# The next heads' 16 maxima tiles spread over the 20 exponential tiles of a block, in a decoder's second layer

## The diff under test

The condition on where a maxima tile follows a score tile is another. Before, maxima tile n followed score tile n for n = 0 to 15, and score tiles 16 to 19 had none. Now the score tiles 0, 5, 10 and 15 have none, and each of the other sixteen is followed by one, so that maxima tile 15 follows score tile 19, the last, ahead of the two sets of products that end the block. The two waits that belong to maxima tiles 0 and 1 move with them. VectorE, ScalarE and the queue of transfers have the same instructions in the same order.

```diff
-                            if g < G - 1 and n < NM:
-                                if n == 0:
+
+                            m = n - 1 - n // 5
+                            if g < G - 1 and n % 5 >= 1:
+                                if m == 0:
                                     there = s * 16 + 16
                                     pe.compute_val(there)
                                     pe.wait_ge(keys_in, there)
-                                if n == 1 and g >= 1:
+                                if m == 1 and g >= 1:
                                     pe.wait_ge(o_norm, g)
-                                maximum(n, GH * (g + 1), (s + count) & 1, (s + count) * NM + (n + M0 - 1))
+                                maximum(m, GH * (g + 1), (s + count) & 1, (s + count) * NM + (m + M0 - 1))
```

## The computation

```python
def _L0_xattn_ref(Q, K, V, mask, W_Q, W_K, W_V, W_O):
    q = _split_heads(Q @ W_Q.T)
    k = _split_heads(K @ W_K.T)
    v = _split_heads(V @ W_V.T)
    scores = jnp.einsum('bhqd,bhkd->bhqk', q, k) / jnp.sqrt(jnp.float32(DK))
    scores = jnp.where(mask == 0, -jnp.inf, scores)
    weights = jax.nn.softmax(scores, axis=-1)
    attn = jnp.einsum('bhqk,bhkd->bhqd', weights, v)
...
x = x + _L0_xattn_ref(_layernorm(x, axis=-1), ctx_1024, ctx_1024, mask_Bx1xSxS2_ik0, ...)
```

## Baseline

| what | value |
|---|---|
| median of 3 runs | 1177.82 us (1175.87 to 1179.1) |
| the profiled execution | 1178.6 us, span 1176.8 us |
| TensorE busy over the span | 918.1 us (78%) |
| VectorE busy over the span | 663.1 us (56%) |
| ScalarE busy over the span | 547.5 us (47%) |
| 345 to 690 us, the passes over the blocks: TensorE, VectorE, ScalarE busy | 317.5, 202.1, 188.5 us of 345 |
| granted TensorE clock in that stretch | 0.96 |

### One profiled run, no edit

How to read it: one execution, slowest core, us unless ns; L and a number is a source line. 1 busy time by engine, 2 the same in 40 slices (tenths; PEclk the granted TensorE clock), 3 DMA queues, 4 the chain that set the end, 5 groups by cost and what they waited for, 6 DMA issues and landing times. The chain is left out here.

```text
span 1176.8 us, 19822 instructions
## 1 busy us (share of the span) xinstructions
PE 918.1 (78%) x6162; PEld 504.1 (43%) x6222; DVE 663.1 (56%) x1729; ACT 547.5 (47%) x929; POOL 180.7 (15%) x105
## 2 busy tenths in 40 slices
PE   5568999836679889889889954686599999996622
PEld 2353443334442222233223222364357777776402
DVE  7777885246656567567567136444454444444387
ACT  3666566625566445455455643323334444442231
POOL 9869882040000000000000010000000000000000
PEclk8868999967689989999999996787799999998755
DMA  3766544035665445455454300001000000000000
GB/s 112 182 154 198 165 142 134 2 117 200 244 216 160 134 128 158 131 142 153 130 150 114 96 19 1 9 1 34 1 1 1 1 0 0 0 0 1 0 30 18
DMA packets 90866, 102.33 MB, mean 87 GB/s; under 512 B 35624, under 2 KB 60140, under 8 KB 90284
## 3 DMA queue, kind: packets, MB, share of 16 engines
q1 hardware_dynamic: 89992, 101.26, 30.2%
q10 hardware_dynamic: 804, 0.20, 0.1%
HBM read 90.27 MB, written 10.96 MB: 86 GB/s over the span
## 5 line engine op out<-in xcount | busy, mean ns | idle before, releaser
L1120 DVE CUSTOM_DVE_ANT_0 bank<-bank,x_bias,x_top 128x640 f32<-128x640 f32 x256 | 213.0, 890 | 88.4 <-PE bank L1261 88.1
L1081 ACT ACTIVATE x_work<-bank 128x512 f32<-128x512 f32 x320 | 183.2, 599 | 133.8 <-PE bank L1362 116.3
L723 POOL TENSOR_SCALAR r_zero<-r_raw 128x1024 bf16<-128x1024 int32 (+1 forms) x56 | 139.2, 2500 | 20.0 <-DMA r_raw<-in_mask_Bx1xSxS_ik 13.1
L1360 PE MATMUL bank<-x_q_aug,x_keys_x 96*128 96x512 bf16 x320 | 128.4, 401 | 12.2 <-DMA x_q_aug<-x_top_rows 8.1
L1362 PE MATMUL bank<-x_bias_T,ident_b 128*128 128x512 bf16 x292 | 116.9, 400 | 0.0
L1259 PE MATMUL bank<-x_keys_m,x_q_aug 96*128 x256 | 106.4, 417 | 8.4 <-DVE x_top L1120 3.5
L408 ACT ACTIVATE a_work<-bank 128x512 f32<-128x512 f32 (+3 forms) x192 | 85.3, 495 | 49.6 <-PE bank L650 40.6
L2052 PE MATMUL bank<-Z,d_pT 128*128 128x128 f32 x816 | 100.1, 277 | 0.0
L2028 PE MATMUL bank<-ZT,d_yq 128*128 128x512 f32 (+1 forms) x208 | 94.9, 592 | 2.4 <-DVE d_top L1915 1.3
L2052 PEld LDWEIGHTS bank<-Z,d_pT 128*128 128x128 f32 x816 | 96.1, 194 | 0.0
L1948 DVE CUSTOM_DVE_ANT_0 d_scores<-bank,d_zero 128x1024 f32<-128x1024 f32 (+1 forms) x49 | 54.4, 1111 | 66.5 <-PE bank L2028 66.5
(11 more groups left out here) (368 smaller groups left out, 1392.6 us busy)
## 6 DMA issues: line engine op xcount, KB each, us to landing
r_raw<-in_mask_Bx1xSxS_ik SPq DMA_DIRECT2D x48, 512.0 KB, 3.7
x_bias_T<-scr_bias SPq DMA_DIRECT2D x80, 256.0 KB, 2.6
x_bias<-scr_mask SPq DMA_DIRECT2D x56, 320.0 KB, 3.2
x_raw<-in_mask_Bx1xSxS_ik SPq DMA_DIRECT2D x3, 2560.0 KB, 10.9
x_keys_x<-scr_k SPq DMA_DIRECT2D x80, 48.0 KB, 1.9
scr_k<-x_k_kept SPq DMA_DIRECT2D x14, 240.0 KB, 2.3
x_keys_m<-scr_k SPq DMA_DIRECT2D x14, 240.0 KB, 2.7
Z<-in_ctx SPq DMA_DIRECT2D x5, 640.0 KB
```

The source lines that it names most:

```text
L723: nc.gpsimd.tensor_scalar(self.zero[:, slot, 0:b - a], self.raw[:, n % 3, 0:b - a], 0.0, None, ALU.is_equal).then_inc(self.marked, 1)
L1081: nc.scalar.activation(probs[:, n % 8, :], bank[:, 1 + n % 3, :], ACT.Exp).then_inc(exp_done, 1)
L1120: nc.vector.tensor_tensor_reduce(out=m_bank(n), in0=m_bank(n), in1=bias[:, qt, :], scale=1.0, scalar=top[:, at:at + 1], op0=ALU.add, op1=A ...
L1360: nc.tensor.matmul(out, keys_x[:AUG, kt, j, :], q_aug[:AUG, GH * g + j, b * 512:(b + 1) * 512], start=True, stop=False)
```

## On the chip

The kernel needs nearly the same time, 0.29% less.

Over 17 runs the changed kernel takes 1175.07 us (1170.19 to 1177.71), the kernel before 1177.82 us (1174.7 to 1180.37). The ratio is 0.9971 with a 95% interval of 0.9959 to 0.9984, so the change gains 3.4 us (2 to 5), where 11 us were forecast; the time lies above the range.

The account below looks back on a forecast made before the run. TensorE sets the pace in the passes, held up in turn by VectorE and ScalarE. Saving 1.0 us in each of 14 blocks, 14 us, less 3 us between groups, gives 11 us: 1166.5 us, range 1160.5 to 1173.

Parts of the forecast that it names:

- That TensorE waits for VectorE in the block, and that spreading removes part of it: Score tiles with maxima: waits for a free maxima place cost about 1.2 us a block; 0.6 us would remain.
- That ScalarE costs 0.37 us at the block's end: Last four tiles, without maxima: the last waits 0.37 us for a place from ScalarE; none after the change.
- That the split comes about 0.4 us too late for the transpose: Between groups: late last reduction and split delay the transpose about 0.4 us, seven times, giving back 3 us.
- The forecast's way to a slower kernel: Between groups: late maxima delay split, rows' transfer and next start, 7 x 2.5 = 17 us against 14; 1182 us; slower 0.03.

## Looking back

### Why the prediction was wrong in size

The main cause of the small gain is that the last maxima now end in the gap between two groups, so that the gaps take back half of what the blocks win. The spreading saved 0.59 us in a block at full clock, about 8 us over 14 blocks, and the seven gaps took 4.3 us back (28.1 to 32.4 us). The forecast had 14 us and 3 us for these two. So most of its miss, 6 us, lies in the blocks, and 1.3 us in the gaps. That a late end costs time is shown by moving the last maxima tile alone to the block's end, with nothing spread: the kernel became 0.78% slower (9 us). With the reductions narrowed so that VectorE holds nobody up, the changed order was 14 us slower than the old one in one run of each, but 3.8 us of that had come about before the first pass, where both do the same work.

**That TensorE waits for VectorE in the block, and that spreading removes part of it: right.** The forecast took these waits for 1.2 us of a block before. With reductions over 448 of 640 columns the block fell from 19.67 to 18.44 us, by 1.23 us. What would remain after the change was put at 0.6 us; with the same narrow reductions the changed kernel's block fell from 19.08 to 18.32 us, so 0.76 us remained. So the part removed was 0.6 us in the forecast and 0.47 us in fact, which makes 1.8 us over 14 blocks.

**That ScalarE costs 0.37 us at the block's end: wrong, and the term that was mis-sized most.** It came from a weight load's wait. The matmul of that tile started 0.47 us after the one before it, where a free one starts after 0.44 us. With the exponentials at the end made half as wide, the block fell by 0.11 us. The term is 0.26 us too large, which makes 3.6 us over 14 blocks. So the gain of a block was 0.59 us and not 1.0 us, and 14 blocks gave 8 us and not 14.

**That the split comes about 0.4 us too late for the transpose: right.** It waits 0.37 us, where before the split was done long ahead, and from the last product to the issue of the rows' transfer it is 0.96 us instead of 0.52 us: seven times 0.44 us are 3.1 us, for which 3 us were forecast. With the score tiles 4, 9, 14 and 19 bare instead of 0, 5, 10 and 15 the wait was gone. The forecast's way to a slower kernel, gaps longer by over 2 us each, did not come about: the mean gap grew by 0.6 us.

**What the sum left out: the transfer of the rows between groups.** The forecast had no term for it. The last of the block's mask loads waits for the last maxima, whose mask rows it overwrites. With the maxima late, it is issued 1.47 us ahead of the transfer of the rows instead of 2.0 to 2.4 us, and the transfer, for which the next group's first matmul waits, takes longer. In the middle five gaps it took a mean of 3.62 us before and 4.03 us after. Over all the kernels that were run the same mean was 3.29 to 3.62 us where the load came early, 3.99 to 4.16 us where it came late, and 3.34 us in the changed kernel with that load cut from 320 KB to 4 KB. The Trainium skill, in "DMA: Bandwidth & Descriptors", section "Issuing engines are not separate DMA queues", says that transfers started by different engines run on the same 16 DMA engines and interleave. The traces here agree: the rows go out on ScalarE's queue and the mask on SyncE's, and with the load cut the share of the DMA engines in the gap fell from 0.74 to 0.51 and the transfer by 0.69 us. In the two profiled executions this part is 1.2 us over seven gaps: 2.0 us more in the middle five, and 0.9 us less in the first and the last. In the last no mask load goes ahead of the rows, but in the first it does, as late as in the others (1.44 us), and the transfer took 2.86 us against 3.29 before; why it was short there is not shown.

**The sum.** Fourteen times 0.59 us saved, 3.1 us for the late split and 1.2 us for the transfer leave 4.0 us; the runs gained 3.4 us. That the two are so near is in part chance: in the profiled pair 1.5 us of the gain are clock in the last group, which the change does not touch. And taking away one cost of the gaps alone did not make the kernel measurably faster: without the wait for the split it took 1172.8 us, with the mask load cut 1174.7 us, against 1175.1 us, and in both profiles the slow starts after the gaps were 2 us longer. So the terms are read from the traces, and only the late end as a whole is shown in a total. The mean granted clock is 0.881 over the 17 runs of the changed kernel and 0.881 over 29 runs of the kernel before, so the clock takes no visible part in this difference. How the half-speed stretches behind a gap come about in the other kernels was not settled: they differ by more than these terms, and what part of the 9 and the 14 us above they explain as a consequence of a longer gap, and what part as chance, stays open (in the profiles the slow starts grew by 4.0 and 5.4 us).

### What to carry to other kernels

Spreading a feeder stage evenly over a longer loop also moves its end. Before the gain per iteration is counted, follow what waits for the last of it: the serial chain behind the loop, and transfers that reuse its buffers, which an in-order queue then issues later and beside others. And size a wait by the distance between matmul starts, not by the wait noted at a weight load: 0.37 us noted there were 0.03 us of distance, and removing its cause gave 0.11 us; 0.31 us noted there, in the kernel with narrow reductions, were none.

### What the runs showed of the hardware that was not expected

In the kernel with short exponentials, the clock after a gap was at half, 1.2 GHz, in every second group and stayed at 2.4 GHz in the others, with gaps of nearly one length (the granted clock was 0.50 from 434.00 to 435.00 and 1.00 from 437.00 to 438.00). The first 10 us of four successive groups in the windows view:

```profile
430.00:440.00 10.00, 9.86 (x40) 3.52 (x42) 7.02 (x16) 4.78 (x8) 0.00 (x0) 0.71 0.22 59
475.50:485.50 10.00, 9.83 (x53) 3.43 (x54) 8.15 (x19) 6.51 (x11) 0.00 (x0) 1.00 0.29 80
518.70:528.70 10.00, 9.78 (x40) 3.53 (x42) 7.02 (x16) 4.78 (x8) 0.00 (x0) 0.71 0.22 59
564.30:574.30 10.00, 9.91 (x52) 3.44 (x54) 8.13 (x19) 6.49 (x11) 0.00 (x0) 1.00 0.29 77
```

The gaps ahead of these four were 4.16, 4.00, 4.12 and 4.08 us, and the next, of 3.98 us, was followed by a slow stretch again, so the length alone doesn't decide between 1.2 and 2.4 GHz here. Nor was TensorE idle throughout: ahead of the slow group at 429.96 it stood idle for 1.92 and 1.24 us, ahead of the fast one at 475.49 for 1.86 and 1.14 us, with short work between. A slow group made 40 matmuls in its first 10 us and a fast one 52 or 53, and its first block took 22.0 us instead of 19.5 us: 2.5 us each time, four times what the spreading saves in a block. The Trainium skill, in "TensorE: Matmul & The Clock Gate", section "What's actually happening", says that one and the same kernel can show a different number of matmuls at the low clock from run to run; here the groups of one run differ as well.
